# A two-layer image tower: later weight loads, time steps on GpSimd, another order of input loads, dummy matmuls

## What was changed

The loads of the second layer's experts 0 to 5 wait until the attention weights and both halves of layer 0's rows have landed, and go one expert at a time, `clear(1)` behind the third. Joining the softplus of channel groups 1 and 2 with the raw value, and the product with x, go from VectorE to GpSimd; ScalarE keeps relu(raw - 30) in place of the raw value, which GpSimd adds. xT's second half is loaded behind both halves of xtok. Dummy 128x128 matmuls (`warm`) are added at four places of TensorE's program.

```diff
--- before.py
+++ after.py
@@ -176,6 +176,7 @@
         wconv = sb("wconv", [P, DC, CONV])
         bconv = sb("bconv", [P, DC])
         bdt = sb("bdt", [P, DC])
+        over = sb("over", [P, DC])
         negA = sb("negA", [P, DC, NS])
         dskip = sb("dskip", [P, DC])
 
@@ -326,11 +327,15 @@
 
             load(wp, "wp")
             load(gin[:], "gin")
-            for n in range(2):
+            def load_columns(n):
                 k = slice(n * (PK // 2), (n + 1) * (PK // 2))
                 sp.dma_start(xT[:, k, :], a["xT"][:, k, :]).then_inc(sem(f"ld_xT{n}"), 16)
+
+            load_columns(0)
+            for n in range(2):
                 m = slice(n * (NT // 2), (n + 1) * (NT // 2))
                 sp.dma_start(xtok[:, m, :], a["xtok"][:, m, :]).then_inc(sem(f"ld_xtok{n}"), 16)
+            load_columns(1)
             load(win, "win")
             load(wconv[:], "wconv", "small")
             load(bconv[:], "bconv", "small")
@@ -384,12 +389,16 @@
             load(tri[:], "tri", "wr")
             load(identb[:], "identb", "wr")
             load_experts(0, range(E))
-            for e in range(early):
-                sp.wait_ge(sem("tx_mm0"), e + 2)
-                load_whole(1, e)
-            clear(1)
+            sp.wait_ge(sem("ld_attn"), 112)
+            for n in range(2):
+                sp.wait_ge(sem(f"back0_{n}"), 16)
+            load_whole(1, 0)
             for e in range(early):
                 load_landing(1, e)
+                if e + 1 < early:
+                    load_whole(1, e + 1)
+                if e == 1:
+                    clear(1)
             sp.wait_ge(sem("s_mm"), NG * HA)
             load_experts(1, range(early, LATE))
             sp.wait_ge(sem("tx_mm1"), 2)
@@ -444,6 +453,7 @@
 
 
             pe.wait_ge(sem("ld_ident"), 16)
+            warm(7, 10)
 
             def in_project(m, hf, bank):
 
@@ -455,6 +465,7 @@
             for hf in range(2):
                 transposes(xn, 0, (hf,))
                 if hf == 0:
+                    warm(7, 8)
                     pe.wait_ge(sem("ld_win"), 16)
                 pe.wait_ge(sem("tok_y"), 5 + hf)
                 pe.wait_ge(sem("ln_xnT"), hf + 1)
@@ -551,14 +562,14 @@
                     pe.wait_ge(sem("dt_ready"), 1)
                     both_halves(1)
                     pe.wait_ge(sem("dt_min"), 3)
-                    pe.wait_ge(sem("dt_raw"), 1)
+                    pe.wait_ge(sem("dt_over"), 1)
                 if u == 2:
                     pe.wait_ge(sem("bc_split"), 2)
                     pe.wait_ge(sem("dt_ready"), 2)
                     both_halves(2)
                 if u == LAG:
                     pe.wait_ge(sem("dt_min"), 4)
-                    pe.wait_ge(sem("dt_raw"), 2)
+                    pe.wait_ge(sem("dt_over"), 2)
                 c_of = c_units.index(u) * QUAD if u in c_units else None
                 if c_of is not None:
                     spread_c(c_of)
@@ -574,6 +585,7 @@
                     sum_states(u - LAG, 1)
             pe.wait_ge(sem("scan_done"), 2 * UNITS)
             out_project(1, range(DC))
+            warm(3, 10)
 
 
             def route(L):
@@ -691,6 +703,7 @@
                     pe.wait_ge(sem("te_ready"), 1)
                     for n in range(lay.tiles):
                         expert(n)
+                    warm(0, 20)
                 else:
                     pe.wait_ge(sem("rows"), 2)
                     warm(0, 22)
@@ -946,20 +959,20 @@
                 link(nc.scalar.activation(dt, dt, ACT.Exp))
                 nc.scalar.activation(dt, dt, ACT.Ln, bias=1.0).then_inc(sem("dt_ln"), 1)
 
-            def keep_raw(c):
+            def keep_excess(c):
 
                 act.wait_ge(sem("dt_min"), c + 2)
                 if c == 2:
                     act.wait_ge(sem("bc_split"), 2)
                 nc.scalar.activation(dtx[:, c, :].rearrange("p (n t) -> p n t", n=2), ps[:, 8 - 2 * c:10 - 2 * c, 0:TH],
-                                     ACT.Identity, bias=bdt[:, c:c + 1]).then_inc(sem("dt_raw"), 1)
+                                     ACT.Relu, bias=over[:, c:c + 1]).then_inc(sem("dt_over"), 1)
 
             ln_exp(0)
             act.wait_ge(sem("rings_clear"), 1)
             for u in range(UNITS):
                 hf, c, q = u // per_half, u // NQ % DC, u % NQ
                 if q == 0 and hf == 0:
-                    act.wait_ge(sem("dt_ready"), c + 2 if c else 1)
+                    act.wait_ge(*((sem("dt_pool"), c) if c else (sem("dt_ready"), 1)))
                 if u >= DECAY:
                     act.wait_ge(sem("scan_done"), 2 * (u - DECAY + 1))
                 for j in range(QUAD):
@@ -971,11 +984,11 @@
                 last.then_inc(sem("dA_ready"), 1)
                 if u == 0:
                     ln_exp(1)
-                    keep_raw(1)
+                    keep_excess(1)
                 if u == 1:
                     ln_exp(2)
                 if u == 3:
-                    keep_raw(2)
+                    keep_excess(2)
                     ln_exp(3)
                 if u in c_units:
                     k = c_units.index(u)
@@ -1205,8 +1218,21 @@
             pool.wait_ge(sem("ln_xn"), NT)
             for e in range(SPLIT_EARLY):
                 split(0, e)
+            def steps_of(c):
+
+                pool.wait_ge(sem("dt_ln"), c + 2)
+                pool.wait_ge(sem("dt_over"), c)
+                dt = dt_part(c + 1)
+                PV.tensor_tensor(dt, dt, dtx[:, c, :], ALU.add).then_inc(sem("dt_pool"), 1)
+                pool.wait_ge(sem("dt_pool"), c)
+                PV.tensor_tensor(dtx[:, c, :], dt, xc[:, c, :], ALU.mult).then_inc(sem("dtx_made"), 1)
+
             for u in range(UNITS - 1):
                 hf, c, q = u // per_half, u // NQ % DC, u % NQ
+                if u == 0:
+                    steps_of(1)
+                if u == 3:
+                    steps_of(2)
                 pool.wait_ge(sem("scan_done"), 2 * (u + 1))
                 if c == 0:
                     pool.wait_ge(sem("cb_ready"), hf * NS + (q + 1) * QUAD)
@@ -1329,6 +1355,7 @@
 
             for n in range(2 * DC):
                 convolve(n)
+            link(V.tensor_scalar(over[:], bdt[:], -EXP_SAFE, None, ALU.add))
 
             def split_bc(hf):
                 bc, high, mid = ps[0:96, 6 - 2 * hf, 0:TH], half(bcp, hf), half(bcm[64:96], hf)
@@ -1350,19 +1377,11 @@
                                 ALU.add, ALU.min).then_inc(sem("dt_min"), 1)
 
             def steps_of(n):
-                c = max(n - 1, 0)
-                banks, dt = step_banks(n), dt_part(n)
-                dt3 = dt.rearrange("p (n t) -> p n t", t=TH)
+                dt3 = dt_part(n).rearrange("p (n t) -> p n t", t=TH)
                 dve.wait_ge(sem("dt_ln"), n + 1)
-                x, dx = (half(xc[:, c, :], n), half(dtx[:, c, :], n)) if n < 2 else (xc[:, c, :], dtx[:, c, :])
-                if n < 2:
-                    last = V.scalar_tensor_tensor(dt3, banks, bdt[:, c:c + 1], dt3, ALU.add, ALU.max)
-                else:
-                    dve.wait_ge(sem("dt_raw"), n - 1)
-                    last = V.tensor_tensor(dt, dt, dx, ALU.max)
-                last.then_inc(sem("dt_ready"), 1)
+                V.scalar_tensor_tensor(dt3, step_banks(n), bdt[:, 0:1], dt3, ALU.add, ALU.max).then_inc(sem("dt_ready"), 1)
                 dve.wait_ge(sem("dt_ready"), n + 1)
-                link(V.tensor_tensor(dx, dt, x, ALU.mult))
+                link(V.tensor_tensor(half(dtx[:, 0, :], n), dt_part(n), half(xc[:, 0, :], n), ALU.mult))
 
             low_steps(0)
             split_bc(0)
@@ -1377,6 +1396,8 @@
                 dbx = ps[:].rearrange("p b c -> p (b c)")[:, at:at + 2 * TH]
                 x2 = half(dtx[:, c, :], hf).unsqueeze(1).to_broadcast([P, 2, TH])
                 dve.wait_ge(sem("b_mm"), v + 1)
+                if hf == 0 and c and v % (2 * NQ) == 0:
+                    dve.wait_ge(sem("dtx_made"), c)
                 V.tensor_tensor(dbx.rearrange("p (j t) -> p j t", j=2), dbx.rearrange("p (j t) -> p j t", j=2), x2,
                                 ALU.mult).then_inc(sem("dbx_done"), 1)
 
@@ -1411,12 +1432,8 @@
                     split_bc(1)
                 if v == 2:
                     steps_of(1)
-                if v == 4:
-                    steps_of(2)
                 if v == 5:
                     low_steps(3)
-                if v == 7:
-                    steps_of(3)
                 if v % 2 == 1 and v // 2 >= NQ + 2 and (v // 2 - 2) % NQ == 0:
                     skip_and_gate((v // 2 - 2) // NQ - 1)
 
```

## The program it belongs to

```python
h = tok(x)                                  # rms_norm(patches) @ W_proj.T, rms_norm
h = h + ssm(layernorm(h))                   # below
h = h + ffn0(layernorm(h))                  # silu(x @ w1[e]) * (x @ w2[e]) @ w3[e], e = argmax of the route
h = h + attn(layernorm(h))                  # softmax(q k^T / 4) v, projected
h = h + ffn1(layernorm(h))                  # shared expert + two routed experts, hidden width 768

# in ssm
x_ssm = silu(conv(x)); dt = softplus(x_ssm @ W_dt.T + b_dt)
state = state * exp(dt * A) + (dt * x_ssm) * B_t          # for each step, 16 states a channel
y_t   = sum(state * C_t)
```

## The kernel as it stood

| | before |
|---|---|
| median of 3 runs | 523.73 us (523.65 to 527.52) |
| the profiled execution's own time | 526.83 us |
| its span in the profile | 525.0 us |
| granted TensorE clock, mean over the span | 0.897 |
| busy: TensorE, VectorE, GpSimd, ScalarE | 402.1, 379.4, 250.2, 217.5 us |
| TensorE idle before the row-tile transposes (L619), released by the tile loads | 25.7 us in 205 to 290 us, four waits, the longest 13.7 us |
| HBM read, written | 50.10 MB, 10.42 MB |

### Its profile

The page is one execution under the profiler, slowest core; times in us unless marked ns, Lnnn a source line. Parts: engine busy times, 40 slices in busy tenths (PEclk is TensorE's granted clock), DMA queues, the critical chain, the costliest instruction groups (busy, mean ns, idle before and its releaser), DMA issues. The chain is left out here.

```text
span 525.0 us, 8291 instructions
## 1 busy us (share of the span) xinstructions
PE 402.1 (77%) x2553; PEld 267.9 (51%) x2554; DVE 379.4 (72%) x856; ACT 217.5 (41%) x500; POOL 250.2 (48%) x183
## 2 busy tenths in 40 slices
PE   3779557867787752797692998887899999999880
PEld 3757334544464540354462863346756656666540
DVE  1365989999999760554382537998799999989882
ACT  2676745436531020344263451241345554555430
POOL 0039565999997003021024699996077811121110
PEclk9979777899899955898798899998899999999995
DMA  8956603021000002789313432260492331111003
GB/s 281 267 231 209 241 1 110 21 91 41 24 18 0 0 1 76 240 323 356 111 35 89 105 108 64 62 202 25 121 356 64 96 88 36 35 35 37 25 22 110
DMA packets 25777, 57.18 MB, mean 109 GB/s; under 512 B 4608, under 2 KB 14368, under 8 KB 25376
## 3 DMA queue, kind: packets, MB, share of 16 engines
q1 hardware_dynamic: 15152, 43.84, 25.2%
q10 hardware_dynamic: 8288, 8.12, 5.7%
q0 software_dynamic: 2304, 4.80, 2.8%
HBM read 50.10 MB, written 10.42 MB: 115 GB/s over the span
## 5 line engine op out<-in xcount | busy, mean ns | idle before, releaser
L417 PE MATMUL ps<-big 128*128 (+9 forms) x1409 | 268.8, 335 | 61.2 <-DVE big L1392 22.2
L417 PEld LDWEIGHTS ps<-big 128*128 128x128 bf16 (+4 forms) x1409 | 147.2, 117 | 144.2 <-issue 52.2
L1197 POOL DMA_INDIRECT by_token<-big,tag_to x28 | 27.9, 995 | 146.5 <-DVE big L1467 78.0
L1161 POOL TENSOR_TENSOR big<-big 128x1536 bf16<-128x1536 f32 (+3 forms) x34 | 71.7, 2110 | 17.4 <-DVE xn L1272 15.6
L1214 POOL TENSOR_TENSOR big<-big 128x1152 f32<-128x1152 f32 x23 | 60.8, 2642 | 21.0 <-DVE big L1392 15.2
L1392 DVE TENSOR_TENSOR_SCAN big<-big,ps 128x576 f32<-128x576 f32 x48 | 64.9, 1353 | 4.7 <-ACT big L967 0.6
L417 PE MATMUL ps<-big,ident 128*128 128x288 f32 x192 | 62.2, 454 | 1.2 <-DVE big L1426 1.2
L967 ACT ACTIVATE big<-big,negA 128x280 f32<-128x280 f32 x96 | 42.3, 518 | 32.9 <-DVE big L1392 31.0
L1018 ACT ACTIVATE big<-ps 128x512 bf16<-128x512 bf16 x87 | 51.8, 595 | 4.7 <-PE ps L652 4.7
L1049 ACT ACTIVATE ps<-ps 128x256 f32<-128x256 f32 x63 | 23.2, 368 | 65.1 <-PE ps L417 60.3
L1170 POOL TENSOR_TENSOR big<-land 64x768 bf16<-64x768 f32 (+1 forms) x34 | 43.0, 1266 | 2.8
(11 more groups left out here) (159 smaller groups left out, 433.3 us busy)
## 6 DMA issues: line engine op xcount, KB each, us to landing
big<-in_ex SPq DMA_DIRECT2D x9, 768.0 KB, 4.7
land<-in_ex SPq DMA_DIRECT2D x18, 384.0 KB, 3.1
big<-in_ex SPq DMA_DIRECT2D x9, 576.0 KB, 6.4
big<-in_ex SPq DMA_DIRECT2D x8, 512.0 KB, 4.7
land<-in_ex SPq DMA_DIRECT2D x16, 256.0 KB, 2.7
big<-sorted ACTq DMA_DIRECT2D x31, 129.0 KB, 2.1
big<-in_ex SPq DMA_DIRECT2D x8, 384.0 KB, 5.3
sorted<-in_blank SPq DMA_DIRECT2D x1, 2709.0 KB, 13.8
```

Source lines behind the costliest of these rows:

```text
L417: return nc.tensor.matmul(o_, l, r, start=start, stop=stop)
L1161: link(PV.tensor_tensor(wpair[L][:, e, lo:hi, 0], wf32[L][:, e, lo:hi], wpair[L][:, e, lo:hi, 1], ALU.subtract))
L1197: PV.indirect_dma_start(out=by_token[L], out_offset=bass.IndirectOffsetOnAxis(ap=tag_to[:, par:par + 1], axis=0), in_=tl[L].ot[:, par, :], ...
```

## Timing with the edit

The edit saved 2.9% of the run time.

The changed kernel takes 509.61 us (median of 4 runs, 509.26 to 510.68) against 524.61 us in the same comparison: ratio 0.971, 95% interval 0.966 to 0.975. It is 15 us faster; 501 us was forecast, with a range of 494 to 511. The profiled execution took 510.68 us, its span is 508.8 us, and the mean granted clock rose from 0.897 to 0.929. Medians here are over all runs; ratios and intervals leave out slow runs (more than 1.5% above the fastest of the same kernel), of which there is one, of 511.46 us, in the fourth experiment.

The account below looks back on a forecast made before the run. The prediction took layer 0's experts to be held back by tile loads queueing behind weight packets, bounding that gain at 22 us. Its terms gave 523.7 - 18 - 2 - 1 - 1.5 = 501 us, range 494 to 511.

Parts of the forecast that it names:

- Weights out of layer 0's experts: Layer 0's experts: tile loads queue behind the second layer's weights; moving those gains at most 22 us, counted as 18 us.
- Later splits of the second layer's weights on GpSimd: Around attention: splits start 3 to 8 us later, hidden by GpSimd's 18.4 us wait for the second layer's slots; 0 us.
- Time steps on GpSimd: Scan: VectorE loses four operations, 3 us in all; GpSimd gains 5.3 us, mostly hidden; net gain 2 us.
- The fear that GpSimd's extra work would slow a full scan: Scan: GpSimd's 5.3 us falls wholly on it; with a low-clock engine chain setting the experts' pace, 529 us; slower 0.03.
- Dummy matmuls and input order: Earlier squares on ScalarE from loading xT's second half last, about 1 us; dummies raising TensorE's half clock, 1 to 2 us.

Follow-up runs that it names:

- the fourth experiment: The changed kernel with GpSimd's split of the second layer's expert 6 moved behind its second sort; 506.40 us, ratio 0.958.

## Review

### Why the prediction came out as it did

The main cause: while layer 0's experts ran, the second layer's weights and a 2.7 MB copy of blank rows shared the DMA engines with small loads and scatters of row tiles, and taking them out shortened that section from 80.9 to 63.2 us. 15.2 us of the 17.7 us came when the load order alone was changed, with TensorE's waits for tile loads in it down from 12.0 us to none, and about 2 us are the clock that dummy matmuls raised. The next largest gain, 7.2 us, is the scan's, where time steps left VectorE. In the time of the whole kernel the order is another, because 6.8 us of the first gain were lost again behind attention: the later loads alone brought 6.5 us (519.2 us against 525.7 us), and putting only the time steps back cost the changed kernel 9 us (518.7 us). The time of 509.6 us lies in the range of 494 to 511 us, 8.6 us above the 501 us named: 6.8 us that attention and its norm lost and a delay of 4.5 us ahead of the first tile were not in the sum, and the scan gave 5.2 us more than the sum had. Another 0.9 us is that the kernel before took 524.6 us in this comparison and 523.7 us when the forecast was made. That the time lies in the range is in part luck: without the 5.2 us that the scan gave beyond its count it would have been, by this account, about 515 us.

**Weights out of layer 0's experts, counted at 18 us: right in size, the cause seen in part.** The forecast took tile loads to queue behind the weights, and compared TensorE's pace under the loads (43 and 53 matmuls in 10 us) with that behind them (87). After the change the pace is 83 to 84 in the same stretches. What it did not see is the part of the copy: with only the copy moved, the section fell by 9.0 us, and with the weights moved too by 15.2 us. Nor was all of the slow pace the loads': with them moved and no dummy matmul added, TensorE issued 54 in 210 to 220 us, at a granted clock of 0.78.

**Later splits of the second layer's weights on GpSimd ("A delay of 3 to 8 us should vanish in that slack: 0 us"): this step failed.** The delay was about 8 us at the start of GpSimd's splits and 9.6 us at their end, relative to the rows coming back, and GpSimd did keep 16.6 us of slack before the second sort. But the slack was measured on the wrong engine's wait. VectorE's six normalisations behind attention fell into GpSimd's last operations and took 5.83 us in place of 1.79 us; two multiplications in attention took 2.8 and 2.7 us where 1.8 us was the longest before. The section from the first row back to the second layer's rows grew by 6.8 us; the normalisations and one such multiplication are 5 us of that, and the rest was not traced further. With one expert's split moved behind the sort, the six took 1.79 us again and the section was 5.7 us shorter (506.4 us for the kernel, from runs of 501.9 to 511.5 us). Over all traces the six took 5.8 to 8.4 us in the four where GpSimd was still splitting, and 1.8 us in the three where it had ended. The Trainium skill, page SBUF — State Buffer, section "Who interferes with whom", has a VectorE operation in a two-port mode contend with GpSimd for a shared pair of ports, and names `tensor_scalar`, the operation of these normalisations, among those that can enter such a mode: "Whoever issues first gets the shared pair for the whole instruction". It has a VectorE operation with two SBUF inputs contend with a GpSimd one that reads SBUF. The trace agrees: TensorE took up each normalised block when GpSimd went from one operation to the next, and the six took 5.83 us with GpSimd busy and 1.79 us with it idle.

**Time steps on GpSimd, counted at 2 us: the size failed.** The forecast priced VectorE's four operations at 0.745 us each, the duration of an operation that has one operand in PSUM. Those removed have all operands in SBUF, ran against GpSimd, and took 1.33, 1.91, 0.73 and 3.07 us, 7.0 us in all. The scan became 7.2 us shorter, and with the steps back on VectorE 7.3 us longer again (518.7 us). The fear that GpSimd's extra work would slow a full scan did not come true: its four new operations took 5.7 us, and its idle time ahead of the products fell from 21.0 to 1.8 us, so the work fitted where it had been waiting.

**Dummy matmuls and input order, counted at 2 to 3 us: half right.** The forecast had ScalarE square sooner with the second half of xT (the transposed patches) loaded last, and dummy matmuls raise a clock of one half. The first scan starts 2.6 us sooner (at 51.1 to 51.4 us in the four traces with both, at 53.7 to 55.2 us in the three without). In the trace after the change, TensorE starts on the second half of xT after a wait of 1.0 us, VectorE's first embedding comes 1.3 us later, and yet the first normalisation 0.7 us sooner, because ScalarE's squares are done by then. The rest is put down to the clock, which now reads 1.00 from 23 to 35 us, where it was 0.50 and 0.71 in 28 to 36 us. These two were not run apart. The 20 dummies ahead of layer 0's first tile miss their place. They delay it by 4.4 us and give back about 2 us, as the section's first 10 us run at a granted clock of 1.00 with them and 0.69 without; without them the kernel took 508.4 us against 509.6 us, a difference that the intervals leave open and the two traces show.

### What to carry to other kernels

Small loads that a pipeline waits for and bulk transfers that only have to be early enough should not share a stretch, and the copy that nobody looks at may cost as much as the weights: here moving it alone was worth as much in total (6.2 us) as moving everything (6.5 us). When work of GpSimd is delayed, look not only at who waits for its result, but at which VectorE operations it will now run beside. And price an operation by a row with the same operand places under the same neighbours, not by one of the same size.

### What the runs showed of the hardware

- A load of a 129 KB tile took 2.1 us to land with quiet DMA engines, and a median of 7.4 us for the two issued from 235 to 245 us, while weights and the copy ran; the placements' scatter took a median of 7.9 us there, and 2.3 us after the change.
- A 128x576 product in SBUF on VectorE took 3.07 us when it began 0.55 us behind a GpSimd product of 3.01 us. It ended 0.6 us behind that one. One that began with GpSimd idle took 0.73 us.
- Between the last part of the expert table (185.0 us) and the first dummy matmul (193.25 us) TensorE did nothing that the profile shows. Its program has 12 register loads there. That they take the 8.2 us, 0.7 us each, is an inference; no run took them out.
